# A graph attention layer with a routed feed-forward: the node projection moved into the edge softmax stage

## The chip, the cores and the metric

The kernel runs on one core of one Trainium2 chip. The metric is device microseconds of one launch, as the median of several runs. TensorE (PE) does matmuls and transposes, VectorE (DVE) and ScalarE (ACT) elementwise work, GpSimd (POOL) some elementwise work and the indirect copies, and SyncE (SP) issues copies. Copies are issued from the queues of SP, ACT and POOL and carried out by 16 DMA engines. Times below are microseconds (us) from the start of the profiled span.

## What is computed

6250 nodes with 512 features and 106250 edges (sorted by destination, a loop at each node among them) go through a four-head graph attention layer; its result is added to the input, and a feed-forward with two banks of eight routed experts follows. The part that matters here, from the reference (run on the normalised rows, `N` = 6250, 4 heads of 128):

```python
xp = jnp.einsum('ni,hio->hno', x, Wh)            # projection of every node
a_src = jnp.einsum('hno,ho->hn', xp, att_src)    # a node's logits, four as source
a_dst = jnp.einsum('hno,ho->hn', xp, att_dst)    # and four as destination
e = a_src[:, src] + a_dst[:, dst]
e = jnp.where(e > 0, e, NEG_SLOPE * e)
alpha = jax.vmap(lambda l: _segment_softmax(l, dst, N))(e)
msgs = xp[:, src]
out_h = jax.vmap(lambda a, m: jax.ops.segment_sum(a[:, None] * m, dst, num_segments=N))(alpha, msgs)
```

Everything is float32. The softmax and the sums over a node's edges are followed by an output projection, a layer norm and the feed-forward, which the change leaves alone.

## The kernel before

The kernel is a row of stages with a barrier of all engines between two of them (`phase`, line 62). Nodes go in 49 tiles of 128 rows; the last tile has 106. The stages in order:

- `project_nodes` (line 165), 3 to 257 us. For each tile SP loads 256 KB of x; DVE takes the row statistics (`stats`, L251 to L256) and, one tile later, normalises (`normalise`, L261); POOL raises the variance to -1/2 in between (L320). PE turns the tile by four transposes (`turn`, L350), ACT copies it out of PSUM (L369), and PE multiplies it by the weights `wc`, four blocks of 128 by 512 outputs (`project`, L359, each a float32 matmul that stands in the trace as two records). DVE copies the result into `xp` (L268), POOL multiplies it by both attention vectors (L328), DVE sums to eight logits per node (L272), and ACT stores `xp` to `xp_d` (258 KB, L376) and the four source logits to `as_d` (2 KB, L378). All logits stay in `aN`. All buffers have `S` = 4 slots, so a load of tile t waits for `normalise` of tile t-4. Each engine runs its steps from `pipeline` (line 77) with fixed lags in tiles. Beside this, `plan` builds the table of edge groups at tiles 1 to 7 (two copies of edge lists on SP, a broadcast on POOL at L334, small copies that SP waits for at L234 to L240) and gathers rows of it on POOL at tiles 7 and 48 (L339). At the last tile DVE first clears the slot, and only then is the short load issued (L249, L218).
- `unit_rows`, `rows_to_edges`, `gather_logits`, `edges_to_rows`, 257 to 679 us: they read `aN` and `as_d`, and not `xp_d`.
- `edge_softmax` (line 664), 679 to 811 us. POOL adds two sets of logits (L688, four operations), DVE does a long chain in which each operation waits for the one before it (L703 to L764), ACT the exponentials, two per head (L771). Two round trips through DRAM carry values between rows of the table: SP writes `row_d` (L778) and reads it back (L780 to L783), and then the same for `car_d` (L786 to L793). PE has nothing to do.
- `rows_to_edges` again, `aggregate` (from 836 us, gathers rows of `xp_d` by edge), `finish_nodes`, `experts`.

The tile `x10E` (128 partitions by 9280 floats) is first written for good in the second `rows_to_edges`; until then stages borrow its space, so many copies read `x10E<-...`.

## Time and profile before

| | us |
|---|---|
| median of 3 runs | 2997.8 (2991.1 to 2999.0) |
| the profiled execution: its time, its span | 2995.8, 2994.1 |
| `project_nodes` | 3 to 257 |
| stages of the edge table and logits | 257 to 679 |
| `edge_softmax` | 679 to 811 |
| `rows_to_edges`, then `aggregate` and all after it | 811 to 836, to the end |

Stages don't overlap, so a change in one stage is read from that stage alone, from what ends last in it. A busy engine in the average of the whole span says little here.

### The profile page before, as it was taken

How to read it: one execution, taken by the hardware profiler on the slowest of the kernel's cores; microseconds unless marked ns; L12 is line 12 of the kernel's file. 1: busy time of each engine (PE TensorE's matmuls, PEld its weight loads, DVE VectorE, ACT ScalarE, POOL GpSimd, SP SyncE). 2: the span in 40 equal slices, each digit the busy share in tenths (PEclk: the TensorE clock that was granted, in tenths of full speed). 3: DMA queues.
4: the chain of work that ended last, by engine and by line, in shares of the span. 5: the costliest groups of instructions: out<-in, count | busy, mean ns of one | idle time of the engine just before them, and what ended most of it. 6: DMA issues, size and time to landing. Idle time of an engine off the chain costs nothing. (4 is left out here: it accounts for less than half of the span.)

```text
span 2994.1 us, 64128 instructions
## 1 busy us (share of the span) xinstructions
PE 2435.0 (81%) x16259; PEld 1905.6 (64%) x16260; DVE 2045.5 (68%) x5080; ACT 1257.4 (42%) x2939; POOL 1724.1 (58%) x1721
## 2 busy tenths in 40 slices
PE   5994787770178888888888888869999995999998
PEld 2442777770167878887888787735555554666665
DVE  4884676677788888888888888756666664333333
ACT  0111666640145555555555555424433432333333
POOL 3773565541167777777777777611333335666665
PEclk8996999995589999999999999979999998999999
DMA  3553776741067777777777777643445433975775
GB/s 98 131 127 111 206 210 201 202 139 0 1 160 200 200 200 199 203 200 201 200 201 200 199 201 200 181 128 134 123 121 145 119 100 100 218 151 110 124 127 95
DMA packets 297500, 461.68 MB, mean 154 GB/s; under 512 B 142335, under 2 KB 156591, under 8 KB 297378
## 3 DMA queue, kind: packets, MB, share of 16 engines
q0 software_dynamic: 103360, 276.41, 37.3%
q1 hardware_dynamic: 172864, 158.14, 20.4%
q10 hardware_dynamic: 21174, 25.90, 2.5%
q8 instruction: 49, 0.80, 0.1%
q14 instruction: 53, 0.43, 0.1%
HBM read 394.17 MB, written 70.57 MB: 155 GB/s over the span
## 5 line engine op out<-in xcount | busy, mean ns | idle before, releaser
L870 POOL DMA_INDIRECT g<-xp_d,ix x832 | 844.4, 1015 | 255.6 <-issue 207.6
L954 PE MATMUL psO<-g,wh 128*128 x5568 | 722.4, 281 | 0.0
L954 PEld LDWEIGHTS psO<-g,wh 128*128 128x128 f32 x5568 | 685.0, 197 | 0.0
L950 PE MATMUL psO<-first,onehot 128*128 128x134 f32 x1856 | 321.6, 297 | 184.6 <-ACT first L936 175.3
L936 ACT ACTIVATE first<-g,first 128x128 f32 x928 | 320.0, 392 | 331.3 <-SPq L852 327.4
L932 ACT ACTIVATE wh<-onehot,d 128x128 f32<-128x128 f32 x928 | 316.5, 388 | 203.3 <-DVE onehot L899 108.4
L950 PEld LDWEIGHTS psO<-first,onehot 128*128 128x128 f32 x1856 | 255.8, 197 | 223.6 <-ACT first L936 204.6
L608 PE MATMUL psV<-t,loT 128*128 128x196 bf16 x2088 | 266.2, 260 | 84.5 <-DVE acc L580 63.4
L901 DVE TENSOR_TENSOR wh<-onehot,d 128x512 f32<-128x512 f32 x464 | 320.9, 692 | 15.9
L543 POOL DMA_INDIRECT gs<-as_d,ixC x232 | 222.3, 958 | 154.1 <-DMA ixC<-srcE 89.8
L918 DVE TENSOR_TENSOR acc<-acc,psO 128x263 f32 x464 | 196.2, 423 | 135.6 <-PE psO L954 120.4
L1568 POOL DMA_INDIRECT out_x<-yH,ixH x112 | 175.6, 1568 | 147.6 <-PE psTH L1583 134.8
L608 PEld LDWEIGHTS psV<-t,loT 128*128 128x128 bf16 x2088 | 195.2, 101 | 92.3 <-DVE hiT L574 74.0
L899 DVE TENSOR_TENSOR onehot<-nodef,d 128x256 f32<-128x256 f32 x464 | 198.0, 427 | 17.6
L919 DVE TENSOR_TENSOR acc<-acc,psO 128x258 f32 x464 | 193.1, 416 | 0.0
L359 PE MATMUL psX<-wc,xT 128*128 128x512 f32 x392 | 186.6, 622 | 0.0
L1380 PE MATMUL psYF<-woT,rT 128*128 128x512 f32 x392 | 186.6, 620 | 0.0
L609 PE MATMUL psV<-other,hiT 128*128 128x196 bf16 x696 | 179.5, 258 | 0.0
L580 DVE TENSOR_REDUCE acc<-psV 128x392 f32 (+1 forms) x348 | 170.6, 553 | 3.2 <-PE psV L609 2.4
L1560 POOL DMA_INDIRECT acc<-xl_d,ixH x112 | 110.0, 982 | 52.4 <-issue 33.7
L328 POOL TENSOR_TENSOR prod<-xp,att 128x512 f32<-128x512 f32 x98 | 114.2, 1187 | 44.4 <-DVE xp L268 44.4
L628 ACT ACTIVATE x10E<-x10E,nepcol 128x2048 bf16<-128x2048 bf16 x58 | 116.0, 2001 | 55.1 <-DMA x10E<-dlb_d 51.9
(277 smaller groups left out, 3857.2 us busy)
## 6 DMA issues: line engine op xcount, KB each, us to landing
x10E<-dlb_d SPq DMA_DIRECT2D x58, 512.0 KB
lob<-lob_d SPq DMA_DIRECT2D x58, 384.0 KB
hib<-hib_d SPq DMA_DIRECT2D x58, 384.0 KB
g<-xp_d,ix POOLq DMA_INDIRECT x832, 3.8
xp_d<-xp ACTq DMA_DIRECT2D x49, 258.0 KB, 4.8
xpF<-xp_d SPq DMA_DIRECT2D x49, 258.0 KB
xl_d<-xlF ACTq DMA_DIRECT2D x49, 256.0 KB, 2.3
x10E<-in_x SPq DMA_DIRECT2D x48, 256.0 KB, 4.7
```

Of the source, the lines that this page charges most:

```text
L359: last = nc.tensor.matmul(psX[:, j % 2], xT[:, j, k * P:(k + 1) * P], wc[:, k].rearrange("p h o -> p (h o)"), start=(k == 0), stop=(k == K ...
L543: pool.indirect_dma_start(gs[:, s, k], None, as_d, bass.IndirectOffsetOnAxis(ap=ix[:, s, k:k + 1], axis=0)).then_inc(gathered[s], 16)
L608: nc.tensor.matmul(to, loT[:, s, v * P:(v + 1) * P], t3[:, :, part, 0:H], start=(part == 0), stop=False)
L870: pool.indirect_dma_start(g[:, s, k].rearrange("p h o -> p (h o)"), None, xp_d, bass.IndirectOffsetOnAxis(ap=ix[:, s, k:k + 1], axis=0)).t ...
L899: nc.vector.tensor_tensor(onehot[:, w], nodes, d4[:, w, :, 0:1].to_broadcast([P, UT, P]), ALU.is_equal).then_inc(onehot_ready, 1)
L901: nc.vector.tensor_tensor(wh[:, w, :, 0:2], onehot[:, w].unsqueeze(2).to_broadcast([P, UT, 2, P]), d4[:, w, :, 1:3].unsqueeze(3).to_broadc ...
L918: nc.vector.tensor_tensor(here[:, 0:CA], here[:, 0:CA], psO[:, s % 4, 0, 0:CA], ALU.add).then_inc(added, 1)
L919: nc.vector.tensor_tensor(here[:, CA:AW], here[:, CA:AW], psO[:, s % 4, 1, 0:AW - CA], ALU.add).then_inc(added, 1)
L932: nc.scalar.activation(wh[:, w, k, 2], onehot[:, w, k], ACT.Copy, scale=d4[:, w, k, 3:4]).then_inc(heads_act, 1)
L936: nc.scalar.activation(first[:, w, k, 0:HD], g[:, bass.ds(slot_of, 1), k, 0, 0:HD].rearrange("p a o -> p (a o)"), ACT.Copy, scale=first[:, ...
L950: nc.tensor.matmul(psO[:, s % 4, 0, 0:HD + 6], onehot[:, w, k], first[:, w, k], start=(k == 0), stop=(k == UT - 1))
L954: last = nc.tensor.matmul(psO[:, s % 4, bank, at:at + HD + 1], wh[:, w, k, h - 1], g[:, bass.ds(slot_of, 1), k, h].rearrange("p a o -> p ( ...
```

## The change

`project_nodes` becomes `node_logits`: it folds the attention vectors into the weights once (`fold`, on DVE at tile 2: `wa[k, s*4+h]` is the sum over the 128 outputs of head h of `wc * att`), and PE multiplies each turned tile by the eight columns of `wa`. The normalised, turned tile goes to a new DRAM tensor `xT_d`. `edge_softmax` becomes `softmax_and_project`: POOL's queue loads the turned tiles back, PE projects them, ACT copies them out and stores `xp_d`, with five slots, beside the softmax. The exponentials of head h stand ahead of ACT's tile 33 + h. The buffers of this are borrowed from `x10E`.

```diff
-        def project_nodes():
+        def node_logits():
-                        def copy_out(n, j):
-                            dve.wait_ge(proj_ready[j], n + 1)
...
-                        def node_logits(n, j):
...
+                        def fold(n, j):
+                            if step_of(n, j) == 2:
+                                dve.wait_ge(w_in, 16 * H)
+                                dve.wait_ge(att_in, 32)
+                                for s in range(2):
...
+                                    nc.vector.tensor_tensor(prod[:], wc[:], att[:, s].unsqueeze(1).to_broadcast([P, KD, H, HD]), ALU.mult).then_inc(folded, 1)
+                                    dve.wait_ge(folded, 2 * s + 1)
+                                    nc.vector.tensor_reduce(wa[:, :, s * H:(s + 1) * H], prod[:], AX_X, ALU.add).then_inc(folded, 1)
-                        pipeline(dve, S, NT, [(0, stats), (1, normalise), (3, copy_out), (4, node_logits), (0, plan)])
+                        pipeline(dve, S, NT, [(0, stats), (1, normalise), (0, fold), (0, plan)])
-                        def multiply(n, j):
...
-                        pipeline(pool, S, NT, [(0, deviation), (3, multiply), (0, plan)])
+                        pipeline(pool, S, NT, [(0, deviation), (0, plan)])
-                        def project(n, j):
+                        def sum_logits(n, j):
...
+                            earlier(pe, logits_ready, n, j, 2)
                             for k in range(KD):
+                                last = nc.tensor.matmul(psA[:, j % 2, 0:2 * H], xT[:, j, k * P:(k + 1) * P], wa[:, k], start=(k == 0), stop=(k == KD - 1))
...
                         def copy_turned(n, j):
                             act.wait_ge(xlT_ready[j], n + 1)
-                            reused(act, proj_ready[j], n, n)
+                            reused(act, logits_summed[j], n, n)
+                            reused(act, xT_stored[j], n * 16, n)
                             nc.scalar.copy(xT[:, j], psT[:, j % 2]).then_inc(xT_ready[j], 1)
...
+                        def keep(n, j):
+                            act.wait_ge(logits_summed[j], n + 1)
...
+                            nc.scalar.copy(aN[:, bass.ds(n * S + j, 1)].rearrange("p a e -> p (a e)"), psA[:, j % 2, 0:2 * H]).then_inc(logits_ready[j], 1)
+                            act.wait_ge(logits_ready[j], n + 1)
+                            act.dma_start(as_d[bass.ts(n * S + j, P), :], aN[:, bass.ds(n * S + j, 1), 0:H].rearrange("p a e -> p (a e)")).then_inc(stored[j], 16)
                         def store(n, j):
...
+                            act.wait_ge(xT_ready[j], n + 1)
+                            act.dma_start(xT_d[bass.ts(n * S + j, P), :], xT[:, j]).then_inc(xT_stored[j], 16)
+                        pipeline(act, S, NT, [(0, copy_turned), (0, store), (1, keep)])
...
-        def edge_softmax():
+        def softmax_and_project():
...
+                        for t in range(NT):
+                            if t >= XR:
+                                pool.wait_ge(projected, t - XR + 1)
+                            pool.dma_start(xT[:, t % XR], xT_d[t * P:(t + 1) * P, :]).then_inc(xT_in[t % XR], 16)
...
+                    @block.tensor
+                    def _(pe):
+                        pe.wait_ge(w_in, 16 * H)
+                        for t in range(NT):
+                            pe.wait_ge(xT_in[t % XR], 16 * (t // XR + 1))
+                            if t >= 2:
+                                pe.wait_ge(xp_ready, t - 1)
+                            for k in range(KD):
+                                last = nc.tensor.matmul(psX[:, t % 2], xT[:, t % XR, k * P:(k + 1) * P], wc[:, k].rearrange("p h o -> p (h o)"),
+                                                        start=(k == 0), stop=(k == KD - 1))
+                            last.then_inc(projected, 1)
```

On DVE, at the third tile of the node stage (`prod` is a product that is summed next). Before, a step of the pipeline from the fifth tile on:

```order
L251 BN_STATS st<-x10E 128x6
L254 BN_AGGR mv<-st 128x2
L256 TENSOR_SCALAR ve<-mv 128x1
L261 TENSOR_SCALAR x10E<-x10E,mv,rstd 128x512
L268 COPY xp<-psX 128x4x128
L272 TENSOR_REDUCE aN<-prod 128x8
```

The same engine with the change, at the third tile:

```order
L253 BN_STATS st<-x10E 128x6
L256 BN_AGGR mv<-st 128x2
L258 TENSOR_SCALAR ve<-mv 128x1
L263 TENSOR_SCALAR x10E<-x10E,mv,rstd 128x512
L273 TENSOR_TENSOR prod<-wc,att 128x2048
L275 TENSOR_REDUCE wa<-prod 128x4x4
L273 TENSOR_TENSOR prod<-wc,att 128x2048
L275 TENSOR_REDUCE wa<-prod 128x4x4
L253 BN_STATS st<-x10E 128x6
```

The copy out and the sum are gone from every step; four operations on 2048 elements stand once, ahead of the statistics of tile 3.

On ACT, one tile inside the loop of the node stage, before:

```order
L369 COPY xT<-psT 128x512
L376 ISA
L376 DMA xp_d<-xp 128x516
L378 ISA
L378 DMA as_d<-aN 128x4
```

and with the change:

```order
L362 COPY xT<-psT 128x512
L373 ISA
L373 DMA xT_d<-xT 128x512
L367 ISA
L367 COPY aN<-psA 128x8
L369 ISA
L369 DMA as_d<-aN 128x4
```

The large store now waits for the copy right ahead of it, and a small copy out of PSUM stands between the two issues.

On ACT, between the logit stage and the second `rows_to_edges`, before (L771 is the exponentials, L463 clears part of the accumulator):

```order
L634 COPY acc<-gs 128x4x4
L518 UNCONDITIONAL_BRANCH
L766 UNCONDITIONAL_BRANCH
L771 ACTIVATE acc<-acc 116x1024 x8
L684 UNCONDITIONAL_BRANCH
L459 UNCONDITIONAL_BRANCH
L463 COPY acc<-zcolD 128x4096
```

With the change the exponentials stand in pairs among the tiles, from tile 33 on:

```order
L804 COPY x10E<-psX 128x4x128
L806 DMA xp_d<-x10E 128x516
L800 ACTIVATE acc<-acc 116x1024 x2
L804 COPY x10E<-psX 128x4x128
L806 DMA xp_d<-x10E 128x516
L800 ACTIVATE acc<-acc 116x1024 x2
L804 COPY x10E<-psX 128x4x128
```

49 pairs of a copy and a store were added here, and the wait for DVE's logits stands in the middle of them.

## Rows read from the trace of the kernel before

**Rows 1.** Windows view, three stages: each engine's busy us (instructions), TensorE clock, DMA share, GB/s.

```profile
2.70:257.00 254.30, 204.44 (x588) 97.57 (x588) 168.91 (x313) 29.99 (x50) 161.76 (x162) 0.93 0.47 115
...
679.00:811.40 132.40, 0.00 (x0) 0.00 (x0) 102.71 (x109) 8.01 (x8) 11.11 (x4) 0.51 0.08 1
811.40:836.00 24.60, 19.89 (x80) 13.85 (x80) 20.86 (x20) 6.20 (x2) 7.82 (x2) 0.50 0.00 1
```

**Rows 2.** Groups by line, first 260 us: busy us, mean ns, idle before, releaser.

```profile
L359 PE MATMUL psX<-wc,xT 128*128 128x512 f32 x392 | 186.6, 622 | 0.0
...
L272 DVE TENSOR_REDUCE aN<-prod 128x1024 f32 (+1 forms) x49 | 59.2, 1209 | 2.3 <-POOL prod L328 2.3
...
L369 ACT COPY xT<-psT 128x512 f32<-128x512 f32 x49 | 28.7, 586 | 210.4 <-PE psT L350 210.4
```

**Rows 3.** Timeline, steady node stage: start us, duration us, engine, line, tiles.

```profile
75.20 3.60 PE L359 MATMUL psX<-wc,xT 128*128 128x512 f32 x8
...
76.70 0.68 DVE L251 BATCH_NORM_STATS2 st<-x10E 128x6 f32<-128x512 f32 x1
...
77.84 0.55 DVE L261 TENSOR_SCALAR x10E<-x10E,mv,rstd 128x512 f32<-128x512 f32 x1
...
79.08 3.60 PE L359 MATMUL psX<-wc,xT 128*128 128x512 f32 x8
...
79.43 0.34 ACTq L376 DMA_DIRECT2D xp_d<-xp  x1
```

**Rows 4.** Timeline, start of the node stage.

```profile
21.11 5.86 PE L359 MATMUL psX<-wc,xT 128*128 128x512 f32 x8
...
21.96 0.34 PEld L359 LDWEIGHTS psX<-wc,xT 128*128 128x128 f32 x1 [0.52 <-issue]
...
47.80 0.70 POOL L334 PARTITION_BROADCAST acc<-acc  x1 [6.27 <-issue]
...
59.45 12.73 SPq L221 DMA_DIRECT2D x10E<-in_x  x5
...
66.11 0.69 DVE L251 BATCH_NORM_STATS2 st<-x10E 128x6 f32<-128x512 f32 x1 [6.11 <-DMA x10E<-in_x]
```

**Rows 5.** Timeline, end of the node stage and begin of the next.

```profile
220.97 0.68 DVE L251 BATCH_NORM_STATS2 st<-x10E 128x6 f32<-128x512 f32 x1
...
233.66 0.69 DVE L251 BATCH_NORM_STATS2 st<-x10E 128x6 f32<-128x512 f32 x1 [8.01 <-DMA x10E<-in_x]
...
256.95 0.51 POOL L400 IOTA uidx<- 1x464 int32 x1 [4.44 <-ACTq L397]
```

**Rows 6.** DMA issues, 80 to 210 us: KB each, median us from issue to landing.

```profile
xp_d<-xp ACTq DMA_DIRECT2D x33, 258.0 KB, 5.4
x10E<-in_x SPq DMA_DIRECT2D x33, 256.0 KB, 4.7
```

**Rows 7.** Windows view, node stage: DMA share and GB/s are the last two.

```profile
12.00:14.00 2.00, 0.00 (x0) 0.00 (x0) 0.00 (x0) 0.00 (x0) 0.00 (x0) 1.00 1.00 390
...
119.00:158.00 39.00, 39.00 (x122) 18.75 (x121) 32.67 (x61) 5.86 (x10) 30.76 (x31) 1.00 0.60 136
```

**Rows 8.** Timeline, matmuls of the aggregation at the full clock.

```profile
903.80 1.50 PE L954 MATMUL psO<-g,wh 128*128 x12
```

**Rows 9.** Timeline, edge softmax stage.

```profile
679.03 11.11 POOL L688 TENSOR_TENSOR acc<-acc 116x1024 f32<-116x1024 f32 x4 [24.22 <-POOLq L67]
...
754.89 0.45 DVE L734 MEMSET cont<- 4x465 f32 x1 [19.27 <-DMA rd<-row_d]
...
774.47 0.48 DVE L755 SCALAR_TENSOR_TENSOR acc<-acc,car 116x256 f32<-116x256 f32 x1 [5.77 <-DMA car<-car_d]
...
794.99 2.00 ACT L771 ACTIVATE acc<-acc 116x1024 f32<-116x1024 f32 x2 [137.78 <-DVE acc L761]
...
805.46 5.00 DVE L764 TENSOR_TENSOR acc<-acc 116x1024 f32<-116x1024 f32 x4
```

**Rows 10.** The page's DMA issues: gathers from GpSimd's queue, us to landing.

```profile
g<-xp_d,ix POOLq DMA_INDIRECT x832, 3.8
```

More of the change, by code:

```diff
@@ L768, in _ @@
                         for h in range(H):
-                            act.wait_ge(logits_ready, 2 * h + 2)
-                            for part in (asv, aself):
-                                nc.scalar.activation(part[:, h], part[:, h], ACT.Exp).then_inc(exp_ready, 1)
+                            act.dma_start(wc[:, :, h], a["Wh"][h].rearrange("(k p) o -> p k o", p=P)).then_inc(w_in, 16)
+                        act.wait_ge(xp_ones, 1)
+                        for t in range(NT):
+                            if EXP_AT <= t < EXP_AT + H:
+                                h = t - EXP_AT
+                                act.wait_ge(logits_ready, 2 * h + 2)
+                                for part in (asv, aself):
+                                    nc.scalar.activation(part[:, h], part[:, h], ACT.Exp).then_inc(exp_ready, 1)
+                            act.wait_ge(projected, t + 1)
+                            if t >= XR:
+                                act.wait_ge(stored[t % XR], 16 * (t // XR))
+                            nc.scalar.copy(xp[:, t % XR, :, 0:HD], psX[:, t % 2].rearrange("p (h o) -> p h o", h=H)).then_inc(xp_ready, 1)
+                            act.wait_ge(xp_ready, t + 1)
+                            act.dma_start(xp_d[t * P:(t + 1) * P, :], xp[:, t % XR].rearrange("p h o -> p (h o)")).then_inc(stored[t % XR], 16)
                         act.wait_ge(exp_ready, 2 * H)
+                        for j in range(XR):
+                            act.wait_ge(stored[j], 16 * ((NT - 1 - j) // XR + 1))
                     @block.sync
```

64 lines of the change are left out of this document (28 added, 36 removed).

## The prediction

> **What bounds the kernel now.** I read the windows view by stage first, because stages don't overlap and the average over the span mixes them. The node stage takes 254 us with PE busy for 204; the edge softmax stage takes 132 us with PE idle and DVE busy for 103 [rows 1]. So the change moves TensorE work out of a stage that TensorE fills into one that DVE fills. The first question is what each stage then costs by its next bound; the second, whether two stages, each with its own bound, sum to less than before.
>
> In the steady node stage one projection starts at 75.20 and the next at 79.08: 3.88 us a tile, at the full clock [rows 3]. Eight records make a projection. At the low clock one follows the other after 0.34 + 0.52 = 0.86 us [rows 4], so at full clock after 0.43, and a projection costs 8 x 0.43 = 3.44 us (its row shows 3.60, with the tail of the last record). The other 0.43 us are the four transposes. Nothing waits ahead of the projections [rows 2]: TensorE ends last there, while the DMA engines are busy for 0.60 of the time [rows 7].
>
> The stage does not run so from its first tile. The edge plan holds it up: GpSimd's broadcast begins at 47.80 after 6.27 us of start-up, SyncE is held in the plan until it issues loads again at 59.45, and the statistics of tile 8 begin at 66.11 [rows 4]. Those of tile 47 begin at 220.97; then the short last load holds VectorE for 8.01 us until 233.66, and the next stage starts at 256.95 [rows 5], 36.0 us after the statistics of tile 47.
>
> In the softmax stage VectorE's chain runs from 679 to 810.5, with waits of 19.27 and 5.77 us for the two round trips through DRAM; the first exponential starts at 794.99 [rows 9].
>
> **The node stage with the change, tile by tile.** All 49 projections go. What could bound a tile then, one by one:
>
> VectorE keeps statistics and normalisation. From the start of the statistics at 76.70 to the end of normalising at 77.84 + 0.55 are 1.69 us [rows 3], so with a gap 1.75 us a tile. The copy out, its wait and the reduction are gone.
>
> ScalarE has in order: the copy 0.59 [rows 2], the wait for itself, the issue of the store 0.34 [rows 3], the small copy out of PSUM, again a wait, the issue of the logits' store. No row has an ACT copy of 8 columns; between nothing and the 0.59 us of the large one I take 0.2. With five hand-overs of some 0.08 us that is 0.59 + 0.34 + 0.2 + 0.34 + 0.4 = 1.9 us. The added waits hold up only work of the same engine.
>
> TensorE has four transposes, 0.43 us at full clock, and eight records that load 128 x 128 weights and stream 8 columns. No row has that form. Twelve records with 129 columns take 1.50 us at full clock, 0.125 each with the tail [rows 8], an upper bound, so at most 1.0 us; a lower bound is nothing. At the low clock the same bound gives 2.0 + 0.86 = 2.9 us. A pessimistic end is the weight load of 0.34 us that a record shows at the low clock [rows 4], 8 x 0.34 + 0.86 = 3.6 us. With only 8 columns to stream I take two thirds of the first bound at either clock: 0.9 to 2.2 us a tile, and so TensorE does not bind.
>
> The loads bind, I think. A load for tile t+3 is issued as tile t-1 has been normalised, 1.69 + about 0.2 us after the statistics of tile t begin, and takes 4.7 us at the median to land [rows 6]; three tiles pass in that time: (1.9 + 4.7) / 3 = 2.2 us a tile. But 4.7 is what a load takes at one tile per 3.88 us. There the DMA engines are busy for 0.60 x 3.88 = 2.33 us per tile, with 136 GB/s [rows 7]. If that work can't be compressed, 2.33 us is a floor and queues lengthen near it. For compressing it speaks that two microseconds at the start carried 390 GB/s [rows 7], though partly in copies of few long pieces. With some queueing (a load of 5.5 us) the loop gives 2.45 us, and this is the value I take. Its ends are 1.9 (loads as cheap as at the start, ScalarE binds) and 3.6.
>
> The page "DMA: Bandwidth & Descriptors" of the Trainium skill, section "Bandwidth", lists 341 GB/s for a 1 MB load. By it the 516 KB that a tile moves take about 1.55 us, an estimate from that page, and the engines would leave the latency of the loop as the bound. The rows so far show 136 GB/s at 0.60, that is 227 at full occupancy, and side with neither; that result is the first rival below.
>
> **The node stage, start and end.** `fold` has two products and two sums over 2048 elements. 1024 elements summed take 1.21 us [rows 2]; four times twice that is 9.7 us on VectorE ahead of tile 3. It stands where VectorE before waited for the first projection, 5.86 us long at the low clock [rows 4]; four transposed tiles and the loads behind it wait, but the plan then holds all of them. The plan's own chain loses the multiplications on GpSimd ahead of the broadcast (two of 1.2 us) and gains nothing else, so I put the statistics of tile 8 at 63.7, 2.4 us earlier than before. If the fold did not hide there, it would cost up to 9.7.
>
> At the end the 8.0 us wait for the last load stays. Behind it before came three projections at mixed clock, multiplications and sums; now remain 3.3 us for two normalisations, about 4 for transposes, copy and logits, and the last store, 5.4 us to landing [rows 6]; GpSimd's four gathers at the end take about as long. From the statistics of tile 47 to the next stage: 1.9 + 8.5 + about 13.6 = 24 us, in place of 36.0.
>
> So the stage ends at 63.7 + 39 x 2.45 + 24 = 183.3, where it ended at 257.0: **73.7 us less**. In general it saves 169.3 - 39 x (us per tile).
>
> **The softmax stage.** GpSimd first has its four additions, 11.11 us from 679.03 [rows 9]; the first load of a turned tile is queued behind them and can't start before 690.2. Loads from GpSimd's queue land 3.8 us after their issue for a gathered tile of the same size [rows 10]; with half a microsecond of start the first projection begins at 694.5. Weights come on ScalarE's queue in that time. The first projection is at the low clock: 5.86 in place of 3.60, 2.3 us more [rows 4]. Then 49 x 3.44 = 168.6 us: **the projections are longer than the stage was**. They end at 865.4; a copy of 0.6, a store of 4.8 to 5.4 and 1 us to the barrier put the next stage at 872.2 in place of 811.4 [rows 1]: **60.8 us more**. GpSimd's part, 49 issues of about 1 us, ScalarE's, under 1.3 us a tile (3.3 with a pair of exponentials), and the loads with five slots lie inside 3.44 us. VectorE's chain ends long before, with 25 us of the 132 being the two waits.
>
> Does VectorE hold the projections up? ScalarE reaches the exponentials after tile 32, at 694.5 + 2.3 + 33 x 3.44 + 0.7 = 811.0, and the logits are there at 795.0 if VectorE is as fast as before [rows 9]: 16 us of slack. At zero contention this wait costs nothing. The later heads follow at 3.5 us each on VectorE, about the pace of the tiles.
>
> **Sum.** -73.7 + 60.8 = -12.9 us: 2995.8 becomes 2982.9 against the profiled execution. The median of the runs is 2.0 above that execution, so I forecast **2984.9**. Both halves are large and the difference small. It is nothing at 2.78 us per tile of the node stage.
>
> **The rivals.** *Loads as fast as their latency allows.* At 2.14 us a tile the node stage saves 85.8 us, the sum is -25.0: 2973. Speaks for it: 390 GB/s for two microseconds; against: the queue at 0.60 occupancy, already 4.7 us for a load. At 1.9 us it would be 2963. Chance 0.15.
>
> *TensorE stays at 1.2 GHz in the node stage and binds it: slower.* In the second `rows_to_edges`, TensorE is recorded busy for 19.9 of 24.6 us in small transposes, and its clock is at 0.50, the lower of its levels, for the whole of it [rows 1]. The new node stage is made of such pieces. With 3.2 us a tile, between 2.9 and 3.6, it saves 44.5, the sum is +16.3: 3014. Against it: at the full clock in the aggregation such records run dense [rows 8]. It decides from 2.78 us a tile, and from 3.0 the kernel is slower by more than can be measured. Chance 0.2, 0.08 of it short of 3.0.
>
> *The round trips of the softmax stage take far longer beside the tiles.* They are thousands of pieces of 4 bytes and had the DMA engines to themselves (share 0.08 in the stage [rows 1]); now tiles are loaded and stored beside them. VectorE waits 25 us for them now [rows 9]; with 38 us on top the logits are 22 us beyond the slack, ScalarE waits at its tile 33, TensorE stops two tiles later, and the sum is +9: 3007. It decides from 16 us. Chance 0.11.
>
> *One of the halves is not as said*, with projections that are held up by loads or a fold that does not hide: within some 10 us of no change. Chance 0.06. The forecast itself (2.25 to 2.75 us a tile, softmax stage longer by 55 to 68) has 0.48.
>
> **How the numbers follow.** A measurement of this kernel can tell about 0.3%, 9 us, from no change. Faster by that needs under 2.55 us a tile with the softmax stage as forecast: 0.37 from the forecast, all of the first rival, together 0.52. Within it: 0.11 of the forecast, 0.08 of the low clock, 0.06 of the round trips, 0.05 of the last, 0.30. Slower: the rest, 0.18. The range reaches from 1.9 us a tile (2963, a little inside it) to a bit short of the low clock's worst: 2967 to 3012.
>
> **What would show it.** Right: the stage after the nodes starts near 183; statistics follow each other at about 2.45 us with VectorE waiting for loads; statistics of tile 8 near 64; in the softmax stage projections 3.44 us apart without gaps from 694.5 less the 74 us, and the exponentials not waiting for VectorE. Wrong: TensorE at 0.50 and full in the node stage, or VectorE or ScalarE without waits there; a gap in the projections at the 33rd tile; DVE's wait for `row_d` far above 19 us; a stage that is not 193 us long.

## The result and the profile after

| | kernel before | changed kernel | forecast |
|---|---|---|---|
| median of 7 runs, us | 2997.82 (2991.07 to 3001.76) | 2978.68 (2971.23 to 2988.26) | 2984.9 |
| ratio of the times | 1 | 0.9941, 95% interval 0.9921 to 0.996 | 0.996 |
| profiled execution: span, us | 2994.1 | 2969.5 | |

The changed kernel is about 0.6% faster. Half of that or more comes from the place of a new tensor in DRAM and not from moved work: with that tensor declared last, the interval of the ratio includes no change (`e9_xT_last` below). The forecast was 6 us too high, and that closeness hides three errors. The stage table shows where they are. A stage is taken from the first instruction of one block to the first of the next, in the profiled execution.

| stage, us | before | forecast | changed | |
|---|---|---|---|---|
| node stage | 254.3 | 180.6 | 177.8 | −76.5 |
| the stages between (plan rows, gathered logits, transposes) | 422.1 | 422.1 | 409.7 | −12.4 |
| softmax stage | 132.4 | 193.2 | 196.0 | +63.6 |
| everything after | 2182.7 | 2182.7 | 2183.3 | +0.6 |

The windows view of the changed kernel, with the columns of [rows 1], for the first three of these:

```profile
2.70:180.54 177.84, 121.80 (x588) 120.53 (x588) 88.72 (x218) 38.07 (x99) 51.70 (x62) 1.00 0.63 164
180.54:590.24 409.70, 309.58 (x3816) 296.95 (x3816) 289.40 (x575) 235.05 (x174) 224.81 (x236) 0.94 0.63 189
590.24:786.20 195.96, 171.91 (x393) 75.60 (x393) 102.56 (x109) 36.27 (x57) 39.05 (x56) 0.95 0.56 138
```

The profiled execution of the changed kernel was the fastest of its seven; it lies 24.6 us under the one of before, while the medians lie 19.1 us apart.

**Node stage.** First the timeline of TensorE in the steady stretch (start, duration, line, tiles), then the groups of 63 to 157 us as in [rows 2]:

```profile
76.16 1.09 PE L343 MATMUL psT<-ident,x10E 128*128 128x128 f32 x4
77.05 1.71 PE L352 MATMUL psA<-wa,xT 128*128 128x8 f32 x8
78.61 1.09 PE L343 MATMUL psT<-ident,x10E 128*128 128x128 f32 x4
...
81.07 1.09 PE L343 MATMUL psT<-ident,x10E 128*128 128x128 f32 x4
```

```profile
L352 PE MATMUL psA<-wa,xT 128*128 128x8 f32 x304 | 65.1, 344 | 0.0
L343 PE MATMUL psT<-ident,x10E 128*128 128x128 f32 x152 | 41.6, 429 | 8.2 <-DVE x10E L263 8.2
...
L253 DVE BATCH_NORM_STATS2 st<-x10E 128x6 f32<-128x512 f32 x39 | 26.9, 691 | 28.2 <-DMA x10E<-in_x 28.2
```

From one set of transposes to the next are 2.45 and 2.46 us, and so it stays from tile 8 to tile 46, with TensorE standing still nowhere between them: 0.89 us from the transposes to the sums, 1.56 us from the sums to the next transposes. The period is the forecast 2.45; the engine is not the forecast one. TensorE was to take at most 2.2 us and the loads were to bind. Yet VectorE does wait for loads as well, 28.2 us ahead of 39 statistics. Two engines show the signs of a bound in the same stretch, and an experiment has to tell how far each would hold the stage alone.

**Softmax stage.** The waits view (engine, what waited, for what: us in total, times, longest):

```profile
DVE cont L745 <- DMA rd<-row_d: 31.9, 1, 31.9
...
PE psX L785 <- DMA x10E<-xT_d: 17.0, 1, 17.0
DVE acc L766 <- DMA car<-car_d: 15.9, 1, 15.9
ACT acc L800 <- DVE acc L772: 10.7, 4, 7.6
PE psX L785 <- ACT x10E L804: 3.9, 1, 3.9
```

The two round trips grew from 19.3 and 5.8 us [rows 9] to 31.9 and 15.9. ScalarE then waits 7.6 us for the logits of head 0 and TensorE 3.9 us for ScalarE's next copy. The timeline at the stage's start and at that place:

```profile
602.42 2.79 POOL L699 DMA_DIRECT2D x10E<-xT_d  x5
...
605.62 5.59 PE L785 MATMUL psX<-x10E 128*128 128x512 f32 x9 [17.00 <-DMA x10E<-xT_d]
...
728.84 2.00 ACT L800 ACTIVATE acc<-acc 116x1024 f32<-116x1024 f32 x2 [7.57 <-DVE acc L772]
...
731.46 10.95 PE L785 MATMUL psX<-x10E 128*128 128x512 f32 x21 [3.94 <-ACT x10E L804]
```

### The profile page after: what moved, and what is told of

The parts are those of the page before. It is cut to its first block and busy times, and to the rows that moved or that the text cites. A ratio compares the mean times of both kernels' runs of the same rounds, so it can differ in the third digit from the quotient of the medians.

```text
span 2969.5 us, 64954 instructions
## 1 busy us (share of the span) xinstructions
PE 2518.7 (85%) x16651; PEld 2000.1 (67%) x16652; DVE 1962.9 (66%) x4986; ACT 1293.6 (44%) x3037; POOL 1642.5 (55%) x1672
## 5 line engine op out<-in xcount | busy, mean ns | idle before, releaser
L938 DVE TENSOR_TENSOR wh<-onehot,d 128x512 f32<-128x512 f32 x464 | 321.0, 692 | 15.9
L936 DVE TENSOR_TENSOR onehot<-nodef,d 128x256 f32<-128x256 f32 x464 | 197.7, 426 | 17.3
L785 PE MATMUL psX<-x10E 128*128 128x512 f32 x392 | 171.9, 601 | 20.9 <-DMA x10E<-xT_d 17.0
L785 PEld LDWEIGHTS psX<-x10E 128*128 128x128 f32 x392 | 75.6, 193 | 116.7 <-issue 116.7
L625 ACT ACTIVATE x10E<-x10E,nepcol 128x2048 bf16<-128x2048 bf16 x58 | 116.0, 2001 | 44.2 <-DMA x10E<-dlb_d 39.4
```

Of the source, the lines that this page charges most:

```text
L785: last = nc.tensor.matmul(psX[:, t % 2], xT[:, t % XR, k * P:(k + 1) * P], wc[:, k].rearrange("p h o -> p (h o)"), start=(k == 0), stop=(k ...
L936: nc.vector.tensor_tensor(onehot[:, w], nodes, d4[:, w, :, 0:1].to_broadcast([P, UT, P]), ALU.is_equal).then_inc(onehot_ready, 1)
L938: nc.vector.tensor_tensor(wh[:, w, :, 0:2], onehot[:, w].unsqueeze(2).to_broadcast([P, UT, 2, P]), d4[:, w, :, 1:3].unsqueeze(3).to_broadc ...
```

## The experiments

Each ratio is against the kernel before, run beside it on the same chip; the kernel before took 2996, 2985 and 2996 us on the chips of the three groups of runs and 2996 in the last.

Stage lengths come from one profile a run, and code that no edit touches scatters in them. The changed node stage took 172.6 to 177.8 us in four profiles (the changed kernel's, `e3_exp36`, `e4_loads_first`, `e9_xT_last`); TensorE's transposes started every 2.453 us from tile 12 to tile 46 in all four, while VectorE's statistics, which run ahead of TensorE by as much as the slots allow, came every 2.315 to 2.458 us. So the pace is read from TensorE or ScalarE where they bind, and differences of 5 us between node stages show nothing by themselves.

### What binds the node stage: TensorE or the loads

`e1_one_sum` takes three quarters of TensorE's new work away:

```diff
-    for k in range(KD):
-        last = nc.tensor.matmul(psA[:, j % 2, 0:2 * H], xT[:, j, k * P:(k + 1) * P], wa[:, k], ...)
+    last = nc.tensor.matmul(psA[:, j % 2, 0:2 * H], xT[:, j, 0:P], wa[:, 0], start=True, stop=True)
```

> Leaves out three of the four products that sum a tile's logits in the node stage (the logits are then wrong); everything else is as in the changed kernel, whose node stage runs at 2.454 us a tile with TensorE recorded busy for 93.1 of 94 us. Theory, TensorE binds the node stage: its work per tile falls by three quarters of 1.71 us, to 1.09 + 0.43 = 1.52 us, so the period falls until the loads or ScalarE stop it, between 1.9 and 2.3 us a tile, and the stage is 39 x 0.15 to 0.55 = 6 to 21 us shorter. Rival, the step of the prediction, the loads bind: the period stays at 2.45 us within 0.03 and the stage at 177.8 us within 2, with TensorE idle for about a third of the time.

Measured: from the statistics of tile 12 to those of tile 47 are 2.415 us a tile, TensorE's transposes start every 2.40 us on the mean (2.453 before the edit), and the node stage takes 174.8 us. The groups of 63 to 157 us:

```profile
L343 PE MATMUL psT<-ident,x10E 128*128 128x128 f32 x156 | 43.5, 434 | 32.9 <-DVE x10E L263 32.7
...
L253 DVE BATCH_NORM_STATS2 st<-x10E 128x6 f32<-128x512 f32 x38 | 26.3, 691 | 26.0 <-DMA x10E<-in_x 25.8
```

TensorE now idles 32.9 us ahead of the transposes, for tiles that VectorE can't normalise yet, and the rate hardly moves. So the loads hold the stage at 2.41 us a tile, just below TensorE's 2.453. The outcome is nearly the rival's (3 us off the stage, not 6 to 21), while the theory had read the first trace rightly: there are two bounds, 2% apart. In the changed kernel it is TensorE that binds, since it never stops and its pace is the same in four profiles; the loads are the next bound. Transposes still take 434 ns when TensorE has gaps. The 0.9925 (0.9901 to 0.9948) of this run is the changed kernel's ratio again; its softmax stage, of the same code, took 203.2 us against 196.0.

`e7_sum1_six` adds the other half, slots:

```diff
-    S = 4
+    S = 6
```

> One of the four products of a tile's logits (the logits are wrong) as in the first run, which took TensorE off the path and left 2.41 us a tile bound by the loads; here with six slots for tiles instead of four, so that a load is issued five tiles ahead, not three. Theory of the prediction, a loop of latency, (1.9 + L) / 3: with five tiles to pass in that time and L of 5 to 6.5 us it falls to (1.9 + L) / 5 = 1.4 to 1.7, and ScalarE binds at about 1.9 to 2.0 us a tile. Rival, the DMA engines are full at 0.83 recorded occupancy and 214 GB/s: a load only takes longer, and the period stays at 2.3 to 2.41 us.

Measured, in a single run: node stage 150.9 us, 27 us less. VectorE's statistics come every 1.93 us. Windows and waits of 63 to 126 us, and two of ScalarE's copies:

```profile
63.00:126.00 63.00, 42.79 (x167) 32.16 (x167) 48.23 (x134) 20.26 (x54) 27.65 (x37) 1.00 0.89 258
```

```profile
PEld psA L351 <- ACT xT L361: 25.9, 26, 1.4
ACT aN L366 <- ACT xT L361: 19.6, 27, 0.8
ACT xT L361 <- ACT aN L366: 16.4, 24, 1.0
```

```profile
101.25 0.58 ACT L361 COPY xT<-psT 128x512 f32<-128x512 f32 x1 [0.64 <-ACT aN L366]
...
103.36 0.58 ACT L361 COPY xT<-psT 128x512 f32<-128x512 f32 x1 [0.64 <-ACT aN L366]
```

No load ends a wait any more. TensorE waits for ScalarE's copy, and ScalarE, but for one wait of 4.5 us, only for its own instructions: it binds. Its pace is not the 1.9 us that the prediction had worked out for it, though. Its copies start 2.11 us apart, and 2.46 at every sixth, 2.19 on the mean from tile 12 to tile 46: the four gaps between its operations are 0.13 to 0.20 us each, 0.67 in all where 0.4 was put. The 1.93 us of the statistics is VectorE running ahead into the six slots. The DMA engines carry 258 GB/s, so they were not full at 208. The loads had bound by their latency over three tiles, as the prediction's loop has it, and not by what they move: three tiles at 2.415 us are 7.2 us, which leaves 5.3 for a load to land beside the 1.9 (5.5 was assumed). The page "DMA: Bandwidth & Descriptors" of the Trainium skill, section "Bandwidth", with its 341 GB/s for a 1 MB load, stood against the floor of 2.33 us that 0.60 occupancy had suggested [rows 7]. The run sides with the page in that there is no such floor; as a rate, 258 GB/s at a share of 0.89 would be 290 when full, an estimate from this run and below the page's figure.

### What TensorE's pieces cost

`e2_wide` gives TensorE more to do, per tile one product that nobody reads:

```diff
+    nc.tensor.matmul(psW[:], xT[:, j, 0:P], wc[:, 0].rearrange("p h o -> p (h o)"), start=True, stop=True)
```

> Adds one matmul of 128 x 128 by 512 columns per tile (two records) to the node stage, into PSUM that nobody reads. Theory A, the transposes (1.09 us a tile) and the sums of logits (1.71) run at the durations of 1.2 GHz because of their form, and a wide matmul beside them brings TensorE to 2.4 GHz: transposes fall to about 0.5 us, sums to about 0.9, the wide one costs 0.86, so 2.3 us a tile, as fast or faster than the 2.454 without it, in spite of the added work. Rival B, these durations are those of the form at any clock: the wide one adds 0.86 us at full clock or 1.72 at the low one, 3.3 to 4.2 us a tile, and the stage is 33 to 70 us longer. Rival C, the loads bind and TensorE's work was filled up by chance: the period stays at 2.45 us under A's durations with TensorE idle between.

Measured: TensorE's transposes start every 2.19 us from tile 10 to tile 28, then every 2.19 to 2.40 us, 2.22 on the mean from tile 12 to tile 46; VectorE's statistics come every 2.34 us with 24.8 us of waits for loads from 63 to 150 us, so here the loads bind. The node stage takes 173.3 us, within the scatter of the unchanged one. Groups of 63 to 157 us, and the window of the steady stretch:

```profile
L354 PE MATMUL psWide<-wc,xT 128*128 128x512 f32 x80 | 46.1, 659 | 0.0
...
L353 PE MATMUL psA<-wa,xT 128*128 128x8 f32 x312 | 39.1, 252 | 0.0
...
L344 PE MATMUL psT<-ident,x10E 128*128 128x128 f32 x156 | 24.3, 280 | 0.0
```

```profile
63.00:150.00 87.00, 87.00 (x531) 65.34 (x529) 55.28 (x149) 27.69 (x74) 30.00 (x37) 0.96 0.85 224
```

The same transposes in the kernel before, from 80 to 210 us, and transposes of 116 columns in its second `rows_to_edges`, where the clock stands at 0.50 [rows 1]:

```profile
L350 PE MATMUL psT<-ident,x10E 128*128 128x128 f32 x132 | 20.4, 277 | 0.0
...
L472 PE MATMUL ptD<-ident,acc 116*128 116x116 f32 x72 | 18.1, 418 | 2.5 <-DVE x10E L480 2.5
```

Theory A. With the wide product transposes take 280 ns each, in the changed kernel 429; sums 252, not 344. 277 is what the transposes took before the change, at 2.4 GHz; 429 goes with 1.2 GHz, as the 418 at 0.50 show. So the changed node stage ran at the lower level all along, although TensorE was recorded busy for 93.1 of 94 us, and added work cost nothing. That the wide product brings the higher level is shown; why the narrow pieces alone stay at the lower one is not. One warning on how to read this: the granted-clock column shows 1.00 for the changed node stage. It shows 1.00 from the program's start, and that was so before the change too, over projections of 5.86 us [rows 4]. The duration of a known instruction is the better witness. "TensorE: Matmul & The Clock Gate", section "Seeing it yourself", of the Trainium skill says that the recorded clock events can be unreliable. This trace agrees: the column has 1.00 beside transposes of 429 ns.

### The softmax stage: exponentials and the first loads

`e3_exp36`:

```diff
-    XR, EXP_AT = 5, 33
+    XR, EXP_AT = 5, 36
```

> ScalarE does the exponentials from its tile 36 on, not from tile 33. In the changed kernel it waits 7.57 us for the logits of head 0 there, and TensorE 3.94 us right after. Theory, these waits cost TensorE about 4 to 7 us: the logits are then ready 3 x 3.43 = 10.3 us before ScalarE wants them, both waits go, and the softmax stage is 4 us shorter (3 to 7), 191 to 193 us in place of 195.9. Rival, the loads and PSUM buffers absorb the wait and the 3.94 us are no loss at the end: the stage stays at 196 within 1.

Measured: 0.9894 (0.9877 to 0.991). The stage takes 191.0 us, 5.0 less than in the changed kernel's profile; the 7.57 us wait at head 0 and TensorE's 3.94 are gone (ScalarE's four waits sum to 3.7, the longest 1.1). The theory's 10 us of margin were not there, though: the logits of head 0 came 143.3 us after the stage's start, 138.6 in the changed kernel, 116.0 before, so tile 36 is just late enough. This run's node stage, of the same code, was 5 us shorter than the changed kernel's, by a shorter wait for the last load.

The 5.0 us are not the edit's worth, for the stage without it is no fixed number. It took 190.9 us in `e8_sp_store`, 191.7 in `e7_sum1_six`, 196.0 in the changed kernel, 199.3 in `e9_xT_last`, 202.0 in `e2_wide` and 203.2 in `e1_one_sum`, and in this order VectorE's wait for `row_d` was 27.9, 28.6, 31.9, 34.6, 36.3 and 39.5 us. The waits views of the stage, first of `e8_sp_store` (which has none of TensorE for ScalarE), then of `e2_wide`, then of this run:

```profile
DVE cont L745 <- DMA rd<-row_d: 27.9, 1, 27.9
...
DVE cont L747 <- DMA rd<-row_d: 36.3, 1, 36.3
...
PE psX L787 <- ACT x10E L806: 8.2, 1, 8.2
...
DVE cont L745 <- DMA rd<-row_d: 36.0, 1, 36.0
```

At a wait of 36 us the later exponentials are worth 11 us (202.0 against 191.0, both on one chip); at one of 28 us nothing is left for them to gain. The waits were 27.9 to 31.7 us in three profiles on one chip and 34.5 to 41.9 in seven on another; whether the chip makes the difference was not tried.

`e4_loads_first`, GpSimd's program in the stage, with the exponentials at tile 39:

```diff
-    for h in range(H):
-        nc.gpsimd.tensor_tensor(aself[:, h], aself[:, h], adst[:, h], ALU.add)...
     for t in range(NT):
+        if t == XR:
+            for h in range(H):
+                nc.gpsimd.tensor_tensor(aself[:, h], aself[:, h], adst[:, h], ALU.add)...
         if t >= XR:
```

> GpSimd issues its first five loads ahead of its four additions, and the exponentials stand at tile 39. In the changed kernel the first load is issued 12.1 us after the stage's start, and TensorE waits 17.0 us. Theory: the first load goes out within 1 us, TensorE starts some 5 to 6 us after the stage's start in place of 15.4 and is never held again, so the stage is 10 us shorter by the start and 4 by the exponentials: 180 to 184 us in place of 195.9, the kernel 2964 to 2968. Rival, the weights on ScalarE's queue end the wait: TensorE then starts at 7 to 10 us, and the gain is 4 to 8 us less. Second rival: VectorE's chain, whose round trips are slower beside tile traffic, ends after 160 us or more, so the exponentials wait even at tile 39 and the gain is nearly all given back.

Measured: 0.988 (0.9864 to 0.9897), 2962.7 us; the stage takes 184.1 us, 11.9 less than in the changed kernel's profile and 6.9 less than in `e3_exp36`, which has the later exponentials alone. The waits view of the stage:

```profile
DVE cont L746 <- DMA rd<-row_d: 34.5, 1, 34.5
DVE acc L767 <- DMA car<-car_d: 17.3, 1, 17.3
...
PE psX L786 <- DMA x10E<-in_Wh: 10.7, 1, 10.7
```

The turned tiles are there early, and the weights end the wait instead: TensorE starts 9.1 us into the stage, not 5 to 6. That is the first rival, and it takes back 3 to 4 us. The second rival did not come: the round trips got slower again (34.5 and 17.3), the logits came some 144 us in, but tile 39 is late enough.

### Parts of the change alone

`e6_fold_only` keeps projection, copy and store in the node stage and folds only the logits; in TensorE's program:

```diff
-    pipeline(pe, S, NT, [(0, turn), (1, sum_logits)])
+    pipeline(pe, S, NT, [(0, turn), (1, project), (1, sum_logits)])
```

> Only the first half of the change: node logits by folded vectors, but every tile is projected, copied out and stored in the node stage as in the kernel before, and the softmax stage is that of before. Theory: VectorE and GpSimd lose work there that didn't bind, and TensorE, which did, gets 8 records more, 0.86 us a tile at full clock (0.252 us each overlapped in the run with the wide matmul, 1.0 us at most): 3.88 + 0.86 = 4.7 us a tile in place of 3.88 for 39 tiles, so the node stage is 30 to 36 us longer than the 254 of before, less 2 to 12 at its start and end, and the kernel takes 3010 to 3030. Rival: if something other than TensorE bound the stage before (VectorE's reduction, GpSimd's products), this is as fast as before or faster, under 2996. The stages between, which nothing of this touches, should take 422 us if their 12 us gain came from the turned tiles or the run's own scatter, and 409 to 414 if it is something that goes with the folded logits.

Measured: 1.0074 (1.0059 to 1.0089), 3008.7 us. 4.71 us a tile; the node stage takes 285.0 us, 30.7 more. One tile on TensorE's timeline:

```profile
101.32 3.60 PE L361 MATMUL psNode<-wc,xT 128*128 128x512 f32 x8
104.76 0.95 PE L371 MATMUL psA<-wa,xT 128*128 128x8 f32 x8
105.57 0.63 PE L352 MATMUL psT<-ident,x10E 128*128 128x128 f32 x4
106.04 3.60 PE L361 MATMUL psNode<-wc,xT 128*128 128x512 f32 x8
```

Folding alone makes the kernel slower: it frees VectorE and GpSimd and adds 0.8 us a tile to the engine that binds. What the change gains in its own two stages comes from moving the projections. The stages between took 409.0 us here, with no projection moved; this is what led to the last two runs.

`e8_sp_store` undoes the placing of the stores:

```diff
-    act.dma_start(xT_d[bass.ts(n * S + j, P), :], xT[:, j]).then_inc(xT_stored[j], 16)
+    sp.dma_start(xT_d[bass.ts(n * S + j, P), :], xT[:, j]).then_inc(xT_stored[j], 16)   # lag 4 on SyncE
```

> Undoes the last part of the change: SyncE issues the stores of the turned tiles too, each four tiles behind the load, in the queue of the loads. Theory: a load is then queued behind the wait for the turned copy of an earlier tile, which stands behind TensorE (2.454 us a tile), and behind the plan's waits on SyncE, so loads go out later: 2.6 to 3.2 us a tile, and the node stage is 6 to 30 us longer than 177.8. ScalarE's gain of 0.34 us a tile is worth nothing, since it waited for TensorE. Rival: the loads stay ahead far enough (the turned copy of tile t-4 is long done when the load of t goes out) and the stage stays within 3 us.

Measured: 0.9951 (0.9937 to 0.9966); node stage 177.4 us against 177.8, TensorE busy for 86.3 of the 87 us from 63 to 150. It came out as the rival had it: to keep the stores out of SyncE's queue is worth next to nothing here, while TensorE holds the pace. Its transposes start every 2.50 us on the mean, not 2.453, with one interval of 3.30; over 34 tiles that is 1.5 us, within the scatter of the stage.

### Spreading the projections over both stages

In the changed kernel VectorE's chain ends some 37 us before the last projection. So some tiles should stay in the node stage. `e5_split` does that with every fourth:

```diff
+    def project(n, j):
+        if j == 0:
+            ...
+            for k in range(KD):
+                last = nc.tensor.matmul(psN[:], xT[:, j, k * P:(k + 1) * P], wc[:, k]..., ...)
...
-    for t in range(NT):
+    for i, t in enumerate([t for t in range(NT) if t % 4]):
```

> Every fourth tile (13 of 49) is projected in the node stage and stored as before; the other 36 are stored turned and projected in the softmax stage, where GpSimd issues five loads ahead of its additions and the exponentials stand behind all tiles. Theory: the two stages are bound by different engines and the work should be spread until both are full. In the node stage a projection costs 3.44 us at full clock in four tiles; with a wide matmul in every tile the transposes ran at 280 ns and the stage at 2.34 to 2.45 us a tile, so if the projections bring the clock up too, four tiles take 4 x 1.29 + 3.44 = 8.6 us of TensorE, below the 9.6 that the loads take, and the node stage stays at 173 to 180 us. The softmax stage needs 9 + 36 x 3.43 + 8 = 141 us for the tiles, and VectorE's chain with the exponentials, 146 + 16 = 162 us, becomes its end, in place of 196 us: 2940 to 2950 in all. Rival: the clock stays low between projections, so four tiles take 4 x 2.454 + 6.9 = 16.7 us, the node stage gets 13 x 6.9 = 90 us longer, and the kernel takes 3020 to 3035.

Measured: 0.9931 (0.9911 to 0.995), less than the loads first alone bring. The softmax stage falls to 157.3 us as said, 26.8 less than in `e4_loads_first`, but the node stage grows by 37.5 to 214.0. The window of 63 to 150 us, and the groups of 63 to 140:

```profile
63.00:150.00 87.00, 81.94 (x371) 56.74 (x372) 41.63 (x110) 19.18 (x53) 21.46 (x27) 0.75 0.60 165
```

```profile
L363 PE MATMUL psNode<-wc,xT 128*128 128x512 f32 x48 | 34.2, 880 | 1.1 <-ACT xT L386 1.1
...
L353 PE MATMUL psT<-ident,x10E 128*128 128x128 f32 x92 | 18.4, 334 | 3.1 <-DVE x10E L266 3.1
```

The clock is granted at 0.75 on the mean: transposes at 334 ns lie between 280 and 430. The loss is somewhat under half of the rival's 90 us. VectorE, which copies the projections out, waits 28.1 us for them in five times, and normalises nothing meanwhile. (The ratios of this run and of `e4_loads_first` are from two chips, with the kernel before at 2985 and 2996 us.)

`e11_spread` has six slots and projects every sixth tile in the node stage, one quarter of it beside each of four tiles; the other two of six get an unread wide product:

```diff
-    pipeline(pe, S, NT, [(0, turn), (1, project), (1, sum_logits)])
+    pipeline(pe, S, NT, [(0, turn), (1, project(0)), (1, sum_logits), (2, project(1)), (3, project(2)), (4, project(3))])
```

> Node stage with six slots for tiles; every sixth tile (9 of 49) is projected there, one of its four products beside each of four tiles, and the other two tiles of six get a product into PSUM that nobody reads, so that TensorE has one wide product per tile. The softmax stage projects the other 40, loads ahead of the additions, exponentials from its tile 38 on. Theory: the slots take the loads off the path (1.93 us a tile were reached with a light TensorE), the wide products bring TensorE's pieces to the durations of 2.4 GHz (0.43 + 0.86 + 0.86 = 2.15 us a tile), so the node stage runs at 2.1 to 2.3 us a tile and ends near 165 us; the softmax stage ends with VectorE's chain at 157 to 165 us from its start instead of 184 with the loads first alone. The kernel is 35 to 50 us faster than before by ratio 0.983 to 0.988 or less. Rival: with one wide product per tile and nothing waiting for loads, TensorE falls back to the lower clock in part, as with whole projections every fourth tile (3.09 us a tile): 2.8 to 3.4 us a tile, the node stage is 25 to 45 us longer than by the theory, and little or nothing is gained over the loads first alone (0.988).

Measured: 0.9969 (0.9958 to 0.9979); 3.16 us a tile, as the rival had it, and a node stage of 220.1 us. The timeline tells why:

```profile
107.06 0.96 PE L377 MATMUL psA<-wa,xT 128*128 128x8 f32 x8
...
109.02 0.69 DVE L274 COPY xpNode<-psNode 128x512 f32<-128x512 f32 x1 [10.20 <-PE psNode L365]
...
111.39 1.11 PE L354 MATMUL psT<-ident,x10E 128*128 128x128 f32 x4 [2.41 <-DVE x10E L267]
112.30 1.71 PE L377 MATMUL psA<-wa,xT 128*128 128x8 f32 x8
```

VectorE stands at its copy for 10.2 us, since the fourth quarter comes four tiles late; behind that copy the tiles for TensorE are queued; TensorE runs dry, waits 2.41 us, and its next sums take 1.71 us where they took 0.96. In this run the gap comes first: the clock is granted at 1.00 from 104 to 111 us and at 0.50 from 111 to 118, and the same sequence of intervals comes back in each round of six tiles. That points to the edit's order, not to the idea, but an order without the gap, with the copy on ScalarE for one, was not tried.

`e12_six_wide` leaves the projections in the softmax stage and puts six slots and the unread wide product together with the loads first and the exponentials at 39:

```diff
-    S = 4
+    S = 6
...
+    nc.tensor.matmul(psW[:], xT[:, j, 0:P], wc[:, 0].rearrange("p h o -> p (h o)"), start=True, stop=True)
...
-    XR, EXP_AT = 5, 33
+    XR, EXP_AT = 5, 39
```

> Six slots in the node stage, one wide product into unread PSUM per tile, all 49 tiles projected in the softmax stage with the loads first and the exponentials at tile 39. Theory: both bounds of 2.41 to 2.46 us a tile go at once, which neither the lighter TensorE alone (2.415) nor the wide product alone (2.34) did; TensorE at 2.15 or ScalarE at 1.93 is next, so 2.1 to 2.3 us a tile, 6 to 14 us less than with four slots, and a ratio of about 0.984 against before. Rival: TensorE's records don't get faster without the waits for loads, and it binds at 2.45 to 2.6: then as the loads first alone, 0.988.

Measured: 0.9832 (0.9813 to 0.985), 2944.6 us, the lowest ratio of all: 51 us under the kernel before on its chip, the 9 to 12 us of the next section among them. The node stage takes 158.2 us. TensorE's transposes start every 2.19 us from tile 12 to the end (0.43 us for them, 0.82 for the sums, 0.94 for the wide product); VectorE's statistics, with six slots to run ahead in, come every 2.06. Groups of 63 to 140 us, and one tile on TensorE's timeline:

```profile
L254 DVE BATCH_NORM_STATS2 st<-x10E 128x6 f32<-128x512 f32 x34 | 23.4, 687 | 0.5 <-DMA x10E<-in_x 0.4
L344 PE MATMUL psT<-ident,x10E 128*128 128x128 f32 x140 | 21.5, 277 | 0.0
```

```profile
100.93 0.60 PE L344 MATMUL psT<-ident,x10E 128*128 128x128 f32 x4
101.36 0.96 PE L353 MATMUL psA<-wa,xT 128*128 128x8 f32 x8
102.18 1.10 PE L354 MATMUL psWide<-wc,xT 128*128 128x512 f32 x2
103.12 0.60 PE L344 MATMUL psT<-ident,x10E 128*128 128x128 f32 x4
```

Load waits are 0.4 us in 34 tiles, and the transposes take 277 ns. Slots alone would not have brought this, as TensorE holds 2.453 by itself (six slots with all four products and no wide one were not run), and the wide product alone stopped at the loads. TensorE is full and binds; ScalarE's 2.19 of `e7_sum1_six` stands right beside it.

### The stages between

Nothing in them is edited, and they got 12 us shorter, in the changed kernel and in all of the first eight runs (407.3 to 414.2). These have one thing in common: a new DRAM tensor of 12.8 MB, declared ahead of the tables that the stages read. `e9_xT_last` moves its declaration:

```diff
-    xT_d = dram("xT_d", [NP, D])
     src_d = dram("src_d", [NG, GE], I32)
...
     car_d = dram("car_d", [9, U])
+    xT_d = dram("xT_d", [NP, D])
```

> The changed kernel with the DRAM tensor of the turned tiles declared last, not third, so that the tables that the stages between read (edge lists, one-hot columns) may lie at the addresses that they had in the kernel before. The stages between took 422.1 us in the profile of before and 408.6 to 414.2 in the eight profiles that have the tensor declared third, one of which moves no projection. Theory, the placement of the tables in DRAM gives the 12 us: these stages take 420 to 424 us here, and the kernel is 10 to 12 us slower than the changed one. Rival, the one profile of before fell high within the scatter of these gathers, or the gain goes with the folded logits: 408 to 415 us here, and the same time as the changed kernel within 0.3%.

Measured: 0.9989 (0.9974 to 1.0005). And the reverse, the kernel before with nothing but that tensor, `e10_before_xT`:

```diff
     as_d = dram("as_d", [NP, H])
+    xT_d = dram("xT_d", [NP, D])
...
+    sp.dma_start(xT_d[0:1, :], a["x"][0:1, :]).then_inc(row_kept, 16)
```

> The kernel before, with nothing of the change but the DRAM tensor of 49 x 128 rows by 512, declared third (one row of it is written by a DMA of 2 KB at the start, so that it is used). Theory: the change proper and the placement of the tables in DRAM are two effects, and placement alone is worth 10 to 14 us in the stages between, which took 421.9 us with the tensor declared last and 408.6 to 414.2 with it declared third: here node stage 254 us as before, the stages between 408 to 415, softmax stage 132, and the kernel 2982 to 2987 where the one before takes 2996, a ratio of 0.995 to 0.997. Rival: placement matters only together with the changed order of stages or the turned tiles' traffic, and the stages between take 420 to 424 us and the kernel as long as before, ratio 0.998 to 1.002.

Measured: 0.9971 (0.9959 to 0.9982). The windows of the stages between, first of `e9_xT_last`, then of `e10_before_xT`:

```profile
177.90:599.80 421.90, 310.26 (x3816) 297.39 (x3816) 288.66 (x576) 235.11 (x174) 222.47 (x236) 0.94 0.63 184
```

```profile
254.10:667.10 413.00, 308.88 (x3816) 295.84 (x3816) 290.36 (x576) 234.95 (x174) 225.23 (x236) 0.90 0.62 188
```

421.9 us without the tensor ahead of the tables (before: 422.1), 413.0 with it. Each is one profile, but six with the tensor ahead, on the chip of `e9_xT_last`, have 408.8 to 414.2. `e10_before_xT` is from another chip than the profile of before; its ratio was measured on one. So the change proper, with the tables where they were, gives −79.1 + 66.9 = −12.2 us by the two stages of `e9_xT_last`; the medians of its runs show 5, and the interval of its ratio includes no change. A line of declaration (with a 2 KB copy into the tensor) takes 9.1 us from these stages on a kernel that is otherwise untouched, and 6.5 from its median; the stages after the softmax stage took 6.7 us more in that profile, 2189.4, which is within the 2182.4 to 2190.5 of all profiles. What in DRAM makes the difference (the tables' addresses, or those of `as_d` against them) was not tried.

## Why the prediction was right or wrong

- **What bounds the kernel, and that two large halves nearly cancel**: held. Before the change, TensorE is the node stage's bound: eight small records more per tile made `e6_fold_only` 30.7 us slower there.
- **"so TensorE does not bind"**: this step failed. The sums and transposes were given 0.9 to 2.2 us a tile, as two thirds of a bound at either clock (two thirds of 1.0 for the sums and 0.43 are 1.1, not 0.9; the 2.2 is right); they take 2.453, with the durations of 1.2 GHz, 1.56 for the sums in place of 1.33 and 0.89 for the transposes. The second rival had the mechanism but priced it at 3.2 us, between 2.9 from records of 129 columns and 3.6 from weight loads of 0.34 us in a row; the sums' records follow each other every 1.56 / 8 = 0.195 us. Below its break-even of 2.78 us a tile, the mechanism came without the slower outcome. Its sign, TensorE at 0.50, would have missed it, as the clock column shows 1.00.
- **"The loads bind"**, at 2.45: not in the changed kernel, where TensorE does, but they are the next bound, at 2.415 by `e1_one_sum` and 2.34 by `e2_wide`. The mechanism, a loop of latency over three tiles, was right, and `e7_sum1_six` confirms the loop by breaking it. That the time came out as forecast is luck, since it is the other bound that stands at 2.45. Only with four slots did the failed step cost the forecast nothing.
- **ScalarE's 1.9 us a tile**: too low; 2.19 by `e7_sum1_six`, its gaps being 0.67 us and not 0.4. So the 2963 of the first rival, at 1.9 us a tile, was out of reach.
- **Start and end of the node stage**: statistics of tile 8 at 62.11 (63.7 forecast), the fold 9.2 us (9.7) and covered, 25.3 us from the statistics of tile 47 to the next stage (24). Held.
- **That nothing else changes**: failed, by 12.4 us. The stages between were taken over from before, as the diff does not touch them, but it adds a tensor in front of what they read. Without it the forecast would have stood 6 us too low against `e9_xT_last`'s median of 2990.9, not 6 too high.
- **The softmax stage's start and pace**: first load at +12.2 us (11.1), TensorE at +15.4 (15.5), 3.43 us a tile (3.44). Held.
- **"At zero contention this wait costs nothing"**: true as it stands, but the contention was there, and the forecast left it out. The round trips took 22.8 us longer, more than the 16 of slack, and 3.9 us reached TensorE. The rival on the round trips had this with 38 us and 0.11. These waits were the mis-sized term: the forecast has the stage at 193.2, it took 196.0, and 190.9 to 203.2 in the six profiles of this code. The forecast's 55 to 68 us more, 187 to 200 in all, leave out two of the six.
- **The sum**: −73.7 + 60.8 was forecast; −79.1 + 66.9 is what the same arithmetic gives with the tables in place. −12.9 and −12.2: each half off by some 6 us, the difference not. The second half is one profile out of a scatter of 12 us, so this agreement is luck too.

## What to carry to other kernels

An added DRAM tensor can move a stage that the diff does not touch; declare it last, or time the old kernel with it, before crediting the edit. Two bounds can lie 2% apart, and then taking either away shows next to nothing (3.0 and 4.5 us of node stage here, where the same code differs by 5 between profiles): take both away at once, as six slots and the faster pieces did for 20 us. Before moving work off TensorE, ask at which clock the small pieces left behind will run, and look at the duration of a known instruction rather than at the clock column. Take a pace from the engine that binds: one that may run ahead into free slots shows another.

## What had not been expected of the hardware

- TensorE, recorded busy for 93.1 of 94 us with 128 x 128 transposes and products of 8 columns, ran them at 429 and 344 ns; with one more product of 512 columns per tile they took 280 and 252. More work, and no more time (173.3 us for the stage against 177.8).
- The order in which DRAM tensors are declared made 9 to 12 us of 422 in stages of small gathers and table loads (413.0 against 422.1 on the kernel before, 409.7 against 421.9 on the changed one).
- Round trips of 4-byte pieces through DRAM, of 19.3 and 5.8 us with the DMA engines idle, took 31.9 and 15.9 us beside tile loads and stores at 138 GB/s; the first took 27.9 to 39.5 us in six profiles of the same code.
